# Macaron block: softmax row sums through GpSimd and one product with ones per unit; a row normalising moved into the next batch

## The edit

The four exponential tiles of a unit stay in four buffers. GpSimd adds key tiles 1 to 3 onto tile 0 in place (`add_rows`, 12 additions of 128 x 384, 256 and 128 elements), after the product of tile 0 with the values has read it. One product of the summed tile with ones (`sums`, 4 matmuls of 512 columns) replaces the 16 matmuls into `pss`; it is placed in the following unit, behind the first chunk of that unit's q projection, or, for the last unit of a batch, behind the first values tile. The inverse of the sums moves with it on ScalarE, to the head of the following unit. `psc` gets a second half. On GpSimd the inverse deviations of the next batch go ahead of `split_context` in the second unit, and adding the output bias goes behind the loop over units. VectorE normalises a batch's four output row tiles (`finish`) in the first unit of the next batch.

```diff
+    DONE_AT = {3: 0, 4: 1, 6: 2, 8: 3}
...
+            if g:
+                found += [("s", g - 1)]
             if not (last and g >= 2):
                 found += [("q", g), ("k", g)]
             if g == 1 and not last:
                 found += [("x", t) for t in range(TB)]
             if not (last and g == 3):
                 found += [("m", g)]
-            if g == 3 and not last:
-                found += [("v", t) for t in range(TB)]
-            if g == 3:
-                found += [("o", t) for t in range(TB)]
-        return found
+        if not last:
+            found += [("v", 0)]
+        found += [("s", NG - 1)]
+        if not last:
+            found += [("v", t) for t in range(1, TB)]
+        return found + [("o", t) for t in range(TB)]
...
-        pt = [sb("pt0", [P, HG, S]), sb("pt1", [P, HG, S - P])]
+        pt = [sb(f"pt{n}", [P, HG, S - n * P]) for n in range(TB)]
...
-        psc, pss = ps("psc", [P, S]), ps("pss", [P, S])
+        psc = ps("psc", [P, 2, S])
...
+                def add_rows(u):
+                    for kt in range(1, TB):
+                        for j in range(HG):
+                            i = u * 12 + ((kt - 1) * HG + j)
+                            if kt == 1 and j == 0:
+                                g.wait_ge(s_pv, u * 4 + 5)
+                                g.sem_inc(s_spare_g, 1)
+                            if kt > 1:
+                                g.wait_ge(s_z, i - HG + 2)
+                                g.sem_inc(s_spare_g, 1)
+                            g.wait_ge(s_e, u * 16 + (kt * HG + j + 2))
+                            g.tensor_tensor(pt[0][:, j, kt * P:S], pt[0][:, j, kt * P:S], pt[kt][:, j, :],
+                                            ALU.add).then_inc(s_z, 1)
...
                 def batch(b):
                     last = whole(b)
                     for g4 in range(NG):
+                        if g4 == 1 and not last:
+                            inverse(b + 1, 0, s_mom, s_rd)
                         if g4:
                             split_context(b, g4 - 1)
-                        if g4 == 1 and not last:
-                            inverse(b + 1, 0, s_mom, s_rd)
-                        if g4 == NG - 1:
-                            add_bias(b)
+                        add_rows(b * NG + g4)
+                    add_bias(b)
                     split_context(b, NG - 1)
                     outputs(b)
...
-                def context(u, g, kt, part):
-
-                    if part == 0:
-                        pe.wait_ge(s_e, u * 16 + (kt * HG + HG + 1))
-                        if kt == 0 and not below(u, 1):
-                            pe.wait_ge(s_ct, u)
+                def context(u, g, kt):
+
+                    pe.wait_ge(s_e, u * 16 + (kt * HG + HG + 1))
+                    if kt == 0 and not below(u, 2):
+                        pe.wait_ge(s_ct, u + 1)
                     for j in range(HG):
                         at = (g * HG + j) * HD
-                        mm = pe.matmul((psc, pss)[part][j * HD:(j + 1) * HD, kt * P:S],
-                                       cst[:, C_ONE:C_ONE + HD] if part else vt[:, kt, at:at + HD],
-                                       pt[kt % 2][:, j, 0:S - kt * P], start=(kt == 0), stop=(kt == TB - 1),
+                        mm = pe.matmul(psc[j * HD:(j + 1) * HD, g % 2, kt * P:S], vt[:, kt, at:at + HD],
+                                       pt[kt][:, j, :], start=(kt == 0), stop=(kt == TB - 1),
                                        skip_group_check=True)
-                    if part == 1:
-                        mm.then_inc(s_pv, 1)
+                    mm.then_inc(s_pv, 1)
+
+                def sums(bk, u, g):
+
+                    out = take(bk, "s", g)
+                    pe.wait_ge(s_z, u * 12 + 13)
+                    for j in range(HG):
+                        mm = pe.matmul(out[j * HD:(j + 1) * HD, :], cst[:, C_ONE:C_ONE + HD], pt[0][:, j, :],
+                                       start=True, stop=True, skip_group_check=True)
+                    mm.then_inc(s_w, 1)
 
                 def attention(bk, b, g, p_on, a_on, x_on):
 
@@ -1173,10 +1198,14 @@
                         out = take(bk, "q", g)
                         if g == 2:
                             pe.wait_ge(s_wfd, bk.read("x", TB - 1)[1])
-                        project(out, (g + 2) % NG, 0, range(DC)).then_inc(s_w, 1)
+                        project(out, (g + 2) % NG, 0, (0,))
+                    if g:
+                        sums(bk, u - 1, g - 1)
+                    if p_on:
+                        project(out, (g + 2) % NG, 0, range(1, DC)).then_inc(s_w, 1)
...
-                            if kt and j % 2:
-                                context(u, g, kt - 1, j // 2)
+                            if kt and j == 2:
+                                context(u, g, kt - 1)
...
-                        values(bk, range(TB))
+                        values(bk, (0,))
+                    sums(bk, b * NG + NG - 1, NG - 1)
+                    if not last:
+                        values(bk, range(1, TB))
                     output(bk, b)
...
-                def probability(u, n):
+                def probability(bk, u, g, n):
                     kt, j = n // HG, n % HG
                     a.wait_ge(s_b, u * 16 + (n + 1))
-                    if j == 0:
-                        a.wait_ge(s_pv, u * 4 + kt)
-                    a.activation(pt[kt % 2][:, j, 0:S - kt * P], psb[:, n % 2, 0:S - kt * P],
+                    if n == 0 and not below(u, 1):
+                        a.wait_ge(s_w, bk.number("s", g - 1) + 1 if g else bk.number("s", NG - 1) + (1 - NU))
+                    if j == 0 and kt and not below(u, 1):
+                        a.wait_ge(s_pv, u * 4 + (kt + 1))
+                        a.wait_ge(s_z, u * 12 + 1)
+                    a.activation(pt[kt][:, j, :], psb[:, n % 2, 0:S - kt * P],
                                  ACT.Exp).then_inc(s_e, 1)
 
-                def inverse_sums(u):
-                    a.wait_ge(s_pv, u * 4 + 5)
+                def inverse_sums(bk, u, g):
+                    a.wait_ge(s_w, bk.number("s", g) + 1)
                     if not below(u, 1):
                         a.wait_ge(s_ch, u)
-                    a.activation(ct[:, :], pss[:, :], ACT.Ln).then_inc(s_rs, 1)
-                    a.wait_ge(s_rs, u * 2 + 1)
+                    a.activation(ct[:, :], psw[:, bk.bank("s", g), :], ACT.Ln).then_inc(s_wfa, 1)
+                    a.wait_ge(s_wfa, bk.read("s", g)[0])
                     a.activation(ct[:, :], ct[:, :], ACT.Exp, scale=-1.0).then_inc(s_rs, 1)
...
+                        if g:
+                            inverse_sums(bk, u - 1, g - 1)
...
-                        inverse_sums(u)
                     if not last:
-                        values(bk)
+                        values(bk, (0,))
+                    inverse_sums(bk, b * NG + NG - 1, NG - 1)
+                    if not last:
+                        values(bk, range(1, TB))
...
-                    v.wait_ge(s_rd2, b * 2 + 2)
-                    for t in range(TB):
-                        if t >= RX:
-                            v.wait_ge(s_n2o[t % RX], stored(b, t % RX) + 16)
-                        elif whole(b):
-                            v.wait_ge(s_n2o[t], stored(b, t))
-                        normed(xn[:, t % RX, :], x2[:, t, :], 1, t).then_inc(s_n2, 1)
+
+                def finish(b, t):
+
+                    if t == 0:
+                        v.wait_ge(s_rd2, b * 2 + 2)
+                    if whole(b) and b == B - 1:
+                        v.wait_ge(s_n2o[t], stored(b, t))
+                    normed(xn[:, t, :], x2[:, t, :], 1, t).then_inc(s_n2, 1)
...
-                                low(bk, u + 2, g, (g + 2) % NG, i // 11)
+                                normalise(u - 1, g - 1)
+                            if i in (9, 12) and not (last and g >= 2):
+                                low(bk, u + 2, g, (g + 2) % NG, i // 12)
+                            if g == 0 and i in DONE_AT and not (whole(b) and b == 0):
+                                finish(b - 1, DONE_AT[i])
```

More of the change, by code:

```diff
@@ L803, in attend @@
     N0, NU = len(FIRST), len(uses(False))
-    A0 = AU = TB
+    A0, AU = TB, TB + NG
     D0, DU = N0 - A0, NU - AU
@@ L812, in __init__ @@
             self.first = b is None
-            self.order = FIRST if self.first else uses(isinstance(b, int))
+            self.order = FIRST if self.first else uses(isinstance(b, int) and b == B - 1)
             self.base = 0 if self.first else b * NU + N0
@@ L822, in reads @@
         def reads(self, n):
-            acts = sum(x == "v" for x, _ in self.order[:max(n, 0)])
+            acts = sum(x in "vs" for x, _ in self.order[:max(n, 0)])
             vecs = max(n, 0) - acts
@@ L976, in attend @@
         s_b, s_e, s_pv = sem("b"), sem("e"), sem("pv")
-        s_rs, s_ct, s_cc, s_ch = sem("rs"), sem("ct"), sem("cc"), sem("ch")
```

(84 more changed lines are left out.)

## The program it belongs to

```python
# x: (8, 512, 512), 16 heads of 32
x = x + 0.5 * ffn(layernorm(x))
qkv = layernorm(x) @ Wqkv.T + b_qkv
scores = q @ k.T / sqrt(32) + alibi_bias          # then the causal mask
p = softmax(scores)                               # exp(s - max) / sum of exp(s - max)
x = x + (p @ v) @ Wout.T + b_out
x = x + 0.5 * ffn(layernorm(x))
```

## Baseline

| what | us |
|---|---|
| time, median of 3 runs | 2904.47 (2904.09 to 2905.18) |
| the profiled execution's own time | 2902.78 |
| its span | 2901.1 |
| TensorE busy (matmul) | 2484.8 (86%) |
| VectorE busy | 1417.7 (49%) |
| ScalarE busy | 1496.0 (52%) |
| GpSimd busy | 1130.9 (39%) |

### Its profile

One profiled execution on the slowest core, in us unless ns is written; L12 is line 12 of the kernel. 1 busy time (PEld: TensorE's weight loads), 2 busy tenths in 40 slices (PEclk: granted clock), 3 DMA queues, 4 the chain that ended last, 5 costly groups with the idle time before them and its releaser, 6 DMA issues. The chain is left out here.

```text
span 2901.1 us, 67640 instructions
## 1 busy us (share of the span) xinstructions
PE 2484.8 (86%) x13105; PEld 1853.8 (64%) x13106; DVE 1417.7 (49%) x3703; ACT 1496.0 (52%) x3702; POOL 1130.9 (39%) x945
## 2 busy tenths in 40 slices
PE   0219999999999737989989999898599999999994
PEld 0107888888888624646556565564478888888883
DVE  8775555555543234454544545443345454555431
ACT  0216666666665423444534445345366666666552
POOL 3434555555555400111111011121256555655552
PEclk9999999999999968999999899998799999999997
DMA  5426787877864432333323333232377787877545
GB/s 154 141 102 170 181 199 170 186 178 193 199 136 54 52 95 60 96 88 100 86 78 96 97 92 83 84 93 60 117 179 182 181 186 182 194 186 187 92 54 148
DMA packets 185351, 377.86 MB, mean 130 GB/s; under 512 B 38157, under 2 KB 89229, under 8 KB 185010
## 3 DMA queue, kind: packets, MB, share of 16 engines
q0 software_dynamic: 76416, 168.58, 29.9%
q1 hardware_dynamic: 97440, 198.30, 23.0%
q10 hardware_dynamic: 11410, 10.14, 1.2%
HBM read 236.63 MB, written 126.88 MB: 125 GB/s over the span
## 5 line engine op out<-in xcount | busy, mean ns | idle before, releaser
L504 POOL DMA_INDIRECT x_rows<-f_ob,f_it x320 | 515.2, 1610 | 580.1 <-SPq L466 230.4
L554 PE MATMUL f_psg<-f_wh,f_xh 128*128 x1280 | 534.6, 418 | 5.0 <-DVE f_xl L722 2.5
L554 PE MATMUL f_psg<-f_wh,f_xl 128*128 x1280 | 504.3, 394 | 0.0
L554 PE MATMUL f_psg<-f_wl,f_xh 128*128 x1280 | 501.6, 392 | 0.0
L496 POOL DMA_INDIRECT f_xg<-xn_rows,f_it x320 | 356.6, 1114 | 112.4 <-issue 88.0
L1357 DVE CUSTOM_DVE_ANT_0 a_psa<-a_psa,cst 128x384 f32<-128x384 f32 (+3 forms) x512 | 251.3, 501 | 272.1 <-PE a_psa L1133 259.6
L1260 ACT ACTIVATE a_pt<-a_psb 128x256 f32<-128x256 f32 (+3 forms) x512 | 215.9, 435 | 252.1 <-PE a_psb L1186 247.4
L651 ACT ACTIVATE f_ob<-f_pso,f_wcol 128x512 f32<-128x512 f32 x320 | 220.4, 689 | 189.9 <-PE f_pso L568 189.0
L1049 POOL CAST a_cth<-a_ct 128x512 fp32r<-128x512 f32 x32 | 19.5, 610 | 708.8 <-DVE a_ct L1377 708.8
L722 DVE TENSOR_TENSOR f_xl<-f_psx,f_xh 128x512 fp32r<-128x512 f32 x320 | 221.2, 691 | 137.6 <-ACT f_xh L632 137.6
L733 DVE TENSOR_TENSOR f_hl<-f_psh,f_hh 128x256 fp32r<-128x256 f32 x320 | 135.8, 424 | 291.5 <-ACT f_hh L658 290.4
(11 more groups left out here) (197 smaller groups left out, 4340.9 us busy)
## 6 DMA issues: line engine op xcount, KB each, us to landing
f_wraw<-w_in SPq DMA_DIRECT2D x128, 768.0 KB, 7.0
a_stq<-a_qk SPq DMA_DIRECT2D x128, 144.0 KB
a_stk<-a_qk SPq DMA_DIRECT2D x128, 144.0 KB
r_xt<-x_in SPq DMA_DIRECT2D x32, 256.0 KB, 4.5
xn_rows<-r_xo SPq DMA_DIRECT2D x32, 256.0 KB, 2.9
a_xt<-x_rows SPq DMA_DIRECT2D x8, 1024.0 KB, 5.5
a_x<-x_rows SPq DMA_DIRECT2D x8, 1024.0 KB, 5.3
x_rows<-a_x POOLq DMA_DIRECT2D x8, 1024.0 KB, 5.0
```

Of the source, the lines that this page charges most:

```text
L504: g.indirect_dma_start(x_d, bass.IndirectOffsetOnAxis(it[:, n:n + 1], 0), ob[:, n % OB, :], None, compute_op=ALU.add).then_inc(s_sca[n % O ...
L554: mm = pe.matmul(psg[:, j, :], x[:, j, k, :], w[:, cols], start=(k == 0 and n == 0), stop=(k == DC - 1 and n == 2))
```

## Expected

The prediction took TensorE to bound the attention, with two breaks a batch from VectorE. Savings of 77 us (breaks) and 24 us (products), less 10 us, made about 90 us: likeliest 2815 us, from 2775 to 2885.

## Timing with the edit

The edit saved 2.3% of the run time.

The changed kernel takes 2838.77 us (median; 2833.63 to 2842.16), against 2904.82 us before in the same comparison: a ratio of 0.9766, 95% interval 0.9754 to 0.9777, or 66 us less. Its profiled execution has a span of 2834.6 us.

The account below looks back on a forecast made before the run.

Parts of the forecast that it names:

- the 90 us: Whole kernel: total saving forecast, 77 + 24 - 10 us.
- The break in the second unit: Second unit: TensorE's 3.87 us stand, VectorE awaiting GpSimd's inverse deviations, should go, with 2 us of slow matmuls.
- The break at the batch's end: Batch's end: TensorE's 3.50 us stand while VectorE normalises rows should go, with 2 us of slow matmuls.
- 77: Attention: both TensorE breaks gone, about 11 us in each of seven batches, 77 us saved.
- The products with ones, less GpSimd's additions: Attention units: 1.6 us saved per unit, less waits on additions; 3 us a batch, 24 us in all.
- the waits on GpSimd that it foresaw: First and third units: TensorE waits about 2 us for GpSimd's additions; second and fourth units hide it.
- The charge of 10 us for later stores and a longer ScalarE chain: Whole kernel: some 10 us taken off the saving for later stores and the longer ScalarE chain.
- The way to a slower end: Most units: additions 11 us, TensorE waits 4 us, clock falls, 6 us lost a unit; 2945 us; slower 0.10.

Follow-up runs that it names:

- the exchange on GpSimd alone: Kernel before with only GpSimd's two calls exchanged, inverse deviations ahead of the split in the second unit: 2863.83 us, ratio 0.986.
- VectorE relieved: Three of four tiles' moments, input and output normalising left out after batch 0: 2818.84 us from both moves alone, 2816.27 us from the changed kernel.

## Review

### Why the prediction held, and which terms were mis-sized

The forecast was 2815 us, 2775 to 2885; 2838.8 us was measured, so the direction and the range held and 66 of the 90 us came. The main cause of the gain is that TensorE's two breaks on VectorE were cut: with the two moves alone (GpSimd's inverse deviations ahead of its split, the output rows normalised in the next batch's first unit) the kernel took 2845.9 us, 60.5 us less than before. The new row sums add little: alone they gave 2908.5 us against 2906.4 us, and on top of the moves 7 us (6 us by the ratios to before, 0.9786 and 0.9766, whose intervals overlap).

**The break in the second unit.** Put at 3.9 us and 2 us of slow matmuls: about right. With the exchange on GpSimd alone the kernel took 2863.8 us, 42.6 us less, and the second unit went from 28.36 to 22.00 us. So 2.5 us lay in the matmuls behind the break, which at the lower clock took 0.63 us where 0.40 us is usual. The Trainium skill, in "TensorE: Matmul & The Clock Gate", section "What's actually happening", says that activity releases the throttle and inactivity brings it back; the granted clock of six batches, 0.94 before and 0.97 with this exchange alone, agrees.

**The break at the batch's end.** Put at 3.5 us and 2 us, and expected to go whole: mis-sized. The move of the normalising is worth 18 us (2863.8 to 2845.9 us), not half of 77. What the term left out is VectorE's jump to the head of its loop. In the kernel before, a gap of 1.1 to 1.4 us stood behind the four normalised rows; without these rows it is 3.0 us of VectorE with nothing to wait for, and 1.7 us of TensorE. VectorE's first maximum of a batch, before and after:

```profile
1595.97 0.30 DVE L1357 CUSTOM_DVE_ANT_0 a_psa<-a_psa,cst 128x128 f32<-128x128 f32 x1 [1.15 <-issue]
```

```profile
1561.88 0.30 DVE L1395 CUSTOM_DVE_ANT_0 a_psa<-a_psa,cst 128x128 f32<-128x128 f32 x1 [2.98 <-issue]
```

With the loop written for two batches a pass, the gap stood behind every second batch only.

**The products with ones, less GpSimd's additions.** Put at 24 us net, 7 us at most came: mis-sized, and for another reason than the waits on GpSimd that it foresaw. Its own figures, 1.6 us saved in four units and 2 us waited in two, make 2.4 us a batch and 19 us. The additions were priced well: 9 us a unit forecast, 8.3 us measured. But TensorE was to wait 2 us for them in two units of a batch, and it waits 0.6 us in one; it had 7.7 us of its own work there (in one batch from 1505.96 us, where the additions begin, to 1513.68 us), not the 7 us assumed. What ate the gain was elsewhere. From the moves alone to the whole change TensorE's waits rose by 4.5 us a batch: for the maxima by 2.75, for the last exponentials by 1.11, for a freed buffer by 0.96, for the additions by 0.63, for the maxima ahead of their transposing by 0.47, less 1.4 us of waits on DMA and on exponentials that vanished. Against that stand 6.4 us of products removed (four times the 1.6 us forecast). Of the 1.9 us left, 0.4 us arrived.

The longest of the new waits is the 1.66 us for the maxima at the end of the first unit. It came with the sums and not with the moved rows: it is there with the sums alone, and 0.47 us with the moves alone. The diff shows what changed on VectorE there. Its `low`, which makes the low part of a projection, moved from behind the maxima 8 and 11 of a unit (counted from 0) to behind 9 and 12, and behind maximum 12 of the first unit the last moments stand as well. So three steps now run in a row, and no maximum is taken for 2.14 us (1572.47 to 1574.61):

```profile
1572.47 0.74 DVE L1384 SCALAR_TENSOR_TENSOR a_qk<-a_psw,a_bqk,a_qk 128x512 fp32r<-128x512 f32 x1
1573.14 0.69 DVE L1352 BATCH_NORM_STATS2 a_st<-a_xt 128x6 f32<-128x512 f32 x1
...
1573.97 0.56 DVE L88 BATCH_NORM_AGGREGATE a_st<-a_st 128x2 f32<-128x6 f32 x4
1574.61 0.70 DVE L1395 CUSTOM_DVE_ANT_0 a_psa<-a_psa,cst 128x512 f32<-128x512 f32 x1
```

With the moves alone it was 1.47 us (1580.15 to 1581.62):

```profile
1580.15 0.69 DVE L1315 BATCH_NORM_STATS2 a_st<-a_xt 128x6 f32<-128x512 f32 x1
1580.98 0.56 DVE L88 BATCH_NORM_AGGREGATE a_st<-a_st 128x2 f32<-128x6 f32 x4
1581.62 0.70 DVE L1358 CUSTOM_DVE_ANT_0 a_psa<-a_psa,cst 128x512 f32<-128x512 f32 x1
```

No kernel kept the sums with `low` at its old places, so this order is read from the rows and was not tested by itself.

The granted clock fell too. In the second units of six batches it was 1.00 each time with the moves alone, and 0.88 to 0.94 with the whole change, behind the wait of 1.66 us; the sum product there took 1.94 us in four of the six batches where 1.06 us is usual. The second unit of one batch, first with the moves alone, then with the whole change (elapsed, busy times, granted clock, DMA share, GB/s):

```profile
1585.36:1607.30 21.94, 21.57 (x157) 13.04 (x154) 14.32 (x45) 14.38 (x26) 1.97 (x2) 1.00 0.31 74
```

```profile
1578.12:1602.28 24.16, 21.72 (x133) 12.97 (x130) 15.52 (x47) 14.21 (x26) 12.15 (x17) 0.93 0.29 70
```

As an estimate, the lengths of these units times what the clock lacks to 1.00 make 1.8 us a batch lost in the second units, and 0.7 us less lost in the first units; the 1.1 us net are most of the 1.5 us that are missing.

In part the 16 small products had covered waits that end when they end anyway: in three units of a batch the last product with the values now waits 0.37 us for its exponentials, where a product with ones stood ahead of it before. GpSimd's additions hardly slowed VectorE down: in six batches it was busy 343.8 us with the moves alone and 346.4 us with the whole change. With three of four tiles' moments and normalising left out on VectorE, the sums were still worth only 2.6 us (2818.8 to 2816.3 us), so the amount of VectorE's work is not what holds them back. But that kernel kept the order at the end of the first unit, and TensorE still waited 1.3 us there. How the rest divides between VectorE's order and the chain of scores, maxima and exponentials was not taken apart further.

**The charge of 10 us for later stores and a longer ScalarE chain.** It was a guess, and no wait of TensorE on a store shows. The waits for the last exponentials do add up to 9.2 us over the attention, but not through a longer chain: at the end of the first unit ScalarE itself had stood 0.88 us waiting for these scores. The charge made the sum come out closer than its terms deserved.

**The way to a slower end.** Additions of 11 us, waits of 4 us and a falling clock in most units: it did not happen, since the additions lasted 8.3 us. Its last part did occur in small: with the sums alone the granted clock fell from 0.94 to 0.90 and nothing was gained.

### What to carry to other kernels

Price a change that takes work from the busiest engine by what the work was covering: read which wait would have ended at the same time without it. Here 54 us of matmul time (96.7 to 42.9 us for the products with ones) gave 7 us at most, and an exchange of two calls on an engine that was busy a tenth of the time gave 43 us. Look also at the small steps that a change shifts along: one that moves a tile later can land beside another and hold up the bottleneck. Test the parts of a combined change alone before keeping all of them.

### What the runs showed of the hardware

VectorE's jump to the head of its loop over batches cost 2.98 to 3.22 us in three kernels (the whole change, the moves alone, the whole change with two batches a pass). It cost nothing visible in the two kernels that leave out three of four tiles' moments and normalising (there VectorE began 0.73 us after the last moments, on data from TensorE). The Trainium skill, in "Runtime: NRT & Kernel Launch", section "Instruction fetch mechanics", says that a taken branch whose target lies outside what is held has to fetch it first; the gap of 3.14 us behind a jump and its absence inside a pass agree with that, but no run here varied the loop's length by itself.

GpSimd's additions of two float32 operands took 1014, 732 and 465 ns for 384, 256 and 128 columns. By lines over the attention (count, busy time, mean ns):

```profile
L1069 POOL TENSOR_TENSOR a_pt<-a_pt 128x384 f32<-128x384 f32 x128 | 125.8, 1014 | 107.4 <-PE a_psc L1180 105.4 <-ACT a_pt L1294 1.3
L1069 POOL TENSOR_TENSOR a_pt<-a_pt 128x256 f32<-128x256 f32 x128 | 89.3, 732 | 0.0
L1069 POOL TENSOR_TENSOR a_pt<-a_pt 128x128 f32<-128x128 f32 x128 | 55.1, 465 | 5.2 <-ACT a_pt L1294 5.2
```

That is 2.14 ns a column ((1014 - 465) / 256) and about 190 ns for an instruction. The Trainium skill, in "GPSIMD Engine Reference", section "Elementwise — side-by-side cycle accounting", has 4497 ns for 2048 columns of such an addition, by an estimate 2.2 ns a column; the trace agrees.

TensorE's granted clock fell behind short waits too. With the whole change and VectorE relieved, no wait of TensorE in the six batches was longer than 1.3 us, and the second units, behind that wait, were granted 0.89 to 0.94; with the moves alone and VectorE relieved, where no wait reached 0.9 us, they were granted 1.00. Not every such wait did it: with the moves alone, behind the waits of 1.7 to 1.8 us at the head of a batch, the first units were granted 0.86 to 1.00.
